# The expert's first matrix: a transfer inside on-chip memory, asked for by SyncE, in place of a copy on VectorE

## The diff under test

SyncE asks for a DMA transfer from `ewHL` to `w1c` for each pair, one pair ahead; the copy on VectorE is gone, and only that of the 128x4 biases (`b1c`) stays there. TensorE waits for the transfer's semaphore (`w1_loaded`, one for each place) and for the biases. On SyncE the loads of rows, before a sequence of their own that each time waits for the ring's slot (`zx_low`), are now asked for in the same loop, four pairs ahead of the loop's pair, behind the transfer of the next pair's matrix.

```diff
@@ -1881,6 +1881,7 @@
 
         def __init__(self, s, u, first):
             self.p, self.rep = TURN * s + u, TURN * first + u
+            self.times = TURN // 2 * s + u // 2 + 1
             self.next = TURN // HALF * s + (u + 1) // HALF + 1
 
     def steps(eng, body, cuts=CUTS):
@@ -1893,14 +1894,28 @@
 
         @block.sync
         def _(sp):
+            def standing(q, rep):
+
+                e = sp.value_load(m.tabi[0:1, ds(q, 1)], min_val=0, max_val=NE - 1)
+                if rep < NE:
+                    sp.wait_ge(sem.ew_low, 2 * (rep + 1))
+                if rep >= 2:
+                    sp.wait_ge(sem.eh_mm, KS * (q - 1))
+                e = apart(sp, e)
+                sp.dma_start(m.w1c[:, rep % 2].rearrange("p i k n -> p i (k n)").bitcast(F32),
+                             m.ewHL[:, ds(e, 1), :, 0:N1].rearrange("p o i n -> p (o i) n").bitcast(F32)).then_inc(sem.w1_loaded[rep % 2], 16)
+
             def rows(at):
-                if at.rep < NDUO:
+                if at.rep + 1 < NDUO:
+                    standing(at.p + 1, at.rep + 1)
+                if at.rep + HALF < NDUO:
                     for half in range(2):
-                        load_rows(sp, m, sem, z_rows, at.p, at.rep, half)
-            for q in range(2, TURN):
+                        load_rows(sp, m, sem, z_rows, at.p + HALF, at.rep + HALF, half)
+            standing(0, 0)
+            for q in range(2, HALF):
                 for half in range(2):
                     load_rows(sp, m, sem, z_rows, q, q, half)
-            steps(sp, rows, [1, GROUPS - 1, GROUPS])
+            steps(sp, rows)
 
         @block.gpsimd
         def _(pool):
@@ -1927,8 +1942,9 @@
                         last = nc.tensor.transpose(ps_z[:, rep % 2, k, ts(half, P)], m.zr[:, slot, ts(k, P)], m.ident[:])
                 last.then_inc(sem.zx_mm, 1)
 
-            def first(p, rep):
-                pe.wait_ge(sem.w1_copied, p + 1)
+            def first(p, rep, times):
+                pe.wait_ge(sem.w1_loaded[rep % 2], 16 * times)
+                pe.wait_ge(sem.b1_copied, p + 1)
                 pe.wait_ge(sem.zx_low, p + 1)
                 if rep >= 2:
                     pe.wait_ge(sem.ex_low, 2 * (p - 1))
@@ -1956,7 +1972,7 @@
                 if rep + 1 < NDUO:
                     turn_in(p + 1, rep + 1, at.next)
                 if rep < NDUO:
-                    first(p, rep)
+                    first(p, rep, at.times)
                 if within(rep - 1, 0, NDUO):
                     second(p - 1, rep - 1)
             turn_in(0, 0, 1)
@@ -2019,17 +2035,12 @@
                 nc.vector.tensor_tensor(m.ewHL[:, e, 1, part], m[f"ew{e}"][:, part], m.ewHL[:, e, 0, part].bitcast(F32), ALU.subtract)\
                   .then_inc(sem.ew_low, 1)
 
-            def standing(q, rep):
+            def b1_of(q, rep):
 
                 e = dve.value_load(m.tabi[0:1, ds(q, 1)], min_val=0, max_val=NE - 1)
                 if rep >= 2:
-                    dve.wait_ge(sem.eh_mm, KS * (q - 1))
                     dve.wait_ge(sem.ex_act, 2 * (q - 1))
-                if rep < NE:
-                    dve.wait_ge(sem.ew_low, 2 * (rep + 1))
                 nc.vector.tensor_copy(m.b1c[:, rep % 2], b1[:, ds(e, 1)].rearrange("p o k -> p (o k)")).then_inc(sem.b1_copied, 1)
-                nc.vector.tensor_copy(m.w1c[:, rep % 2].rearrange("p i k n -> p i (k n)"),
-                                      m.ewHL[:, ds(e, 1), :, 0:N1].rearrange("p o i n -> p (o i) n")).then_inc(sem.w1_copied, 1)
 
             def turned(q, rep, loads):
                 first = 2 * rep % RING
@@ -2073,12 +2084,12 @@
                     if rep + 1 < NE:
                         low(rep + 1, 0)
                         low(rep + 1, 1)
-                    standing(p + 1, rep + 1)
+                    b1_of(p + 1, rep + 1)
                 if rep < NDUO:
                     hidden(p, rep)
                 if within(rep - 1, 0, NDUO):
                     result(p - 1, rep - 1)
-            standing(0, 0)
+            b1_of(0, 0)
             turned(0, 0, 1)
             steps(dve, body)
 
@@ -2093,7 +2104,7 @@
 L3_SEMS = """pos_done zt_act scattered raw3_loaded r_loaded we_low h3a_mm x3_low h3a_act x4_sum sh_act z_low
 sh_mm before_done ye_act r_mm zt_mm rt_step hot_done rank_mm raw_low h3a_low e_mm sh_low s2_mm t3_mm raw_high
 x3_high we_high z_done z_high iota_done rank_const rt_exp xt_mm xt_act x4_stored rt_late tab_done tab_mm pad_done padded
-ew_high we_loaded pad_at ew_low eb_loaded zx_mm zx_high zx_low zw_kept w1_copied b1_copied eh_mm ex_act ex_low
+ew_high we_loaded pad_at ew_low eb_loaded zx_mm zx_high zx_low zw_kept b1_copied eh_mm ex_act ex_low
 eo_mm et_act eo_out added""".split()
 
 
@@ -2136,7 +2147,7 @@
     layer0(nc, m, d, sem)
     layer1(nc, m, d, sem)
     retire(nc, sem)
-    acquire(nc, sem, L2_SEMS + L3_SEMS, (("cw2_loaded", BPC), ("w3_loaded", 2), ("zr_loaded", 8), ("ew_loaded", 8)))
+    acquire(nc, sem, L2_SEMS + L3_SEMS, (("cw2_loaded", BPC), ("w3_loaded", 2), ("zr_loaded", 8), ("ew_loaded", 8), ("w1_loaded", 2)))
     layer2(nc, m, d, sem)
     z_rows = nc.dram_tensor("z_rows", (SPARE + NE * DUO, ZW), F32).ap()
     layer3_shared(nc, m, d, sem, z_rows, out)
```

## The program it belongs to

```python
flat = hidden.reshape(T, d)                      # T = 4096 tokens, d = 256
router_probs = jax.nn.softmax(flat @ router_w + router_b, axis=-1)
topk_probs, topk_idx = jax.lax.top_k(router_probs, TOP_K)          # TOP_K = 2
weights = jnp.zeros_like(router_probs).at[jnp.arange(T)[:, None], topk_idx].add(topk_probs)
...
h1 = jax.nn.gelu(jnp.einsum('td,edh->teh', flat, rw1) + rb1[None], approximate=False)   # E = 8, H = 512
expert_out = jnp.einsum('teh,ehd->ted', h1, rw2) + rb2[None]
mixed = jnp.einsum('ted,te->td', expert_out, weights)
return (shared_out + mixed).reshape(b, s, d)
```

## Where the time went without the edit

| | us |
|---|---|
| median of 3 runs | 1450.44 (1450.12 to 1452.72) |
| the profiled execution's own time | 1444.53 |
| its span in the profile | 1442.8 |
| busy: TensorE, VectorE, ScalarE, GpSimd | 1199.1, 894.9, 735.3, 461.9 |
| mean granted TensorE clock | 0.927 |

### Profiler output for the unedited kernel

The page is one execution under the profiler, slowest core; times in us unless marked ns, Lnnn a source line. Parts: engine busy times, 40 slices in busy tenths (PEclk is TensorE's granted clock), DMA queues, the critical chain, the costliest instruction groups (busy, mean ns, idle before and its releaser), DMA issues. The chain is left out here.

```text
span 1442.8 us, 22524 instructions
## 1 busy us (share of the span) xinstructions
PE 1199.1 (83%) x6327; PEld 911.5 (63%) x6328; DVE 894.9 (62%) x1695; ACT 735.3 (51%) x1448; POOL 461.9 (32%) x406
## 2 busy tenths in 40 slices
PE   3689997455967664899999699999999849999995
PEld 2543332122434442687888588888888748999995
DVE  2425447797989992544343565665665649777773
ACT  1324443564965451354353355444656249777773
POOL 2200000684336664300000213333223255555554
PEclk9999999686987876999999899999999969999998
DMA  5000000100001003313210400111003976555543
GB/s 197 1 0 1 0 1 1 58 0 0 0 16 43 0 0 111 123 59 90 85 58 0 81 1 30 45 45 44 32 11 103 233 275 153 89 88 83 87 72 40
DMA packets 79345, 85.06 MB, mean 59 GB/s; under 512 B 15404, under 2 KB 72228, under 8 KB 79140
## 3 DMA queue, kind: packets, MB, share of 16 engines
q1 hardware_dynamic: 56610, 52.08, 12.7%
q0 software_dynamic: 16608, 27.08, 9.4%
q10 hardware_dynamic: 6050, 4.99, 1.1%
HBM read 52.79 MB, written 31.33 MB: 58 GB/s over the span
## 5 line engine op out<-in xcount | busy, mean ns | idle before, releaser
L1914 POOL DMA_INDIRECT out<-eo,zw x78 | 134.0, 1718 | 116.1 <-DMA out<-eo,zw 96.3
L74 PE MATMUL ex_h<-zxH,w1c 128*128 128x256 f32 x624 | 123.7, 291 | 4.3 <-DVE w1c L2031 2.8
L74 PE MATMUL ex_o<-ewHL,exH 128*128 x624 | 114.0, 283 | 0.0
L74 PEld LDWEIGHTS ex_h<-zxH,w1c 128*128 128x128 f32 x624 | 101.4, 194 | 6.1 <-DVE w1c L2031 4.2
L1040 PE MATMUL l_o<-gH,w_out 128*128 128x512 f32 x128 | 68.4, 534 | 42.5 <-POOL gL L976 26.5
L1151 ACT ACTIVATE h2H__5181<-l_h,biases 128x512 fp32r<-128x512 f32 x64 | 44.1, 689 | 111.1 <-PE l_h L74 106.7
L1828 POOL CAST w2H<-we 128x512 fp32r x64 | 40.9, 660 | 181.3 <-PE l_e L74 174.7
L74 PEld LDWEIGHTS ex_o<-ewHL,exH 128*128 128x128 f32 x624 | 97.3, 192 | 0.0
L416 PE MATMUL l_h<-Y,cnw 128*128 128x512 f32 x192 | 89.4, 609 | 4.1 <-PEq L303 4.1
L74 PE MATMUL ex_h<-zxL,w1c 128*128 128x256 f32 x312 | 89.1, 286 | 0.0
L74 PE MATMUL ex_o<-ewHL,exL 128*128 x312 | 88.4, 283 | 0.0
(11 more groups left out here) (327 smaller groups left out, 3518.7 us busy)
## 6 DMA issues: line engine op xcount, KB each, us to landing
cw<-in_c_w SPq DMA_DIRECT2D x64, 256.0 KB, 3.0
zr<-z_rows SPq DMA_DIRECT2D x78, 129.0 KB, 2.1
z_rows<-pad SPq DMA_DIRECT2D x32, 258.0 KB, 5.6
ew<-in_ew POOLq DMA_DIRECT2D x12, 512.0 KB, 9.3
X<-in_xT SPq DMA_DIRECT2D x8, 512.0 KB, 11.3
out<-xt ACTq DMA_DIRECT2D x8, 512.0 KB, 3.3
cw<-in_c_wT SPq DMA_DIRECT2D x8, 256.0 KB, 7.2
raw_w<-in_f_w SPq DMA_DIRECT2D x2, 1024.0 KB, 6.3
```

Of the source, the lines that this page charges most:

```text
L74: last = nc.tensor.matmul(out, weights[a], data[b], start=start and n == 0, stop=stop and n == len(PARTS) - 1)
L1914: pool.indirect_dma_start(out, bass.IndirectOffsetOnAxis(ap=m.zw[:, t // 2 % KEPT, t % 2, 1:2].bitcast(I32), axis=0), m.eo[:, t % RING], N ...
```

## On the chip

Run time went up by 1.9%.

| | before | after |
|---|---|---|
| median, us | 1450.28 (1449.84 to 1452.72) | 1478.62 (1473.9 to 1481.9) |
| ratio | | 1.0189, 95% interval 1.0157 to 1.0222 |
| span of the profiled execution | 1442.8 | 1474.7 |
| busy, VectorE / GpSimd | 894.9 / 461.9 | 854.7 / 451.4 |

The account below looks back on a forecast made before the run. The prediction saw TensorE and GpSimd's chain of adding scatters at nearly the same pace in the steady part, not VectorE. It summed 20 us for steady pairs and 6 for early ones to 26, giving 1476 us, range 1448 to 1512.

Parts of the forecast that it names:

- The first term: Steady part of the expert stage: transfers delay scatters by about 0.6 us a pair over 33 pairs, 20 us.
- the second: First six pairs: the matrix is on TensorE's path, so the transfer costs 1 us a pair, 6 us in all.
- First pairs: First six pairs: a longer landing replaces the 1.24 us copy, VectorE is relieved; 1 us a pair counted, 6 in all.
- a relief of VectorE: First six pairs: VectorE, freed of the 1.24 us copy, was set against the longer landing, leaving 1 us a pair.
- the premise: Steady pairs: a 1 MB transfer is 2.9 us of all DMA engines; with the share already 0.53, the sum fills them.
- the price: Steady pairs: a scatter's landing gets 0.9 to 1.3 us later; after 0.35 paid back, about 0.6 us a pair.
- the steady term: 33 steady pairs: transfers delay GpSimd's adding scatters by about 0.6 us each, 20 us.
- The payback: Steady pairs: without VectorE's copy stretching a scatter, some 0.35 us, half of the stretch, are paid back.

## Review

### Why the total came out and its two terms did not

The prediction said 1476 us and 1478.62 were measured; the direction and the size held. It got there by 20 us for the steady pairs, where it saw the scatters, by which GpSimd adds the results to the output, delayed by the transfers, and 6 us for the first six pairs. The first term was far too high and the second far too low, so that the sum came so close was luck. **The main cause is the other one: the transfers of the first 8 pairs.** With those alone and the copy kept for the rest, the kernel took 1475.1 us against 1451.67, 23.4 us of the 28.3.

- **First pairs: the step that failed, mis-sized about fourfold.** That the matrix is on the path of the first pairs was right. The cost was put at 1 us a pair, with a relief of VectorE set against the longer landing; no number stood behind that 1 us. But in these pairs each expert is split only just before it is needed: the transfers of pairs 3, 5 and 7 were asked for some 0.12 us after the split ended, and a landing of some 5.5 us then stood where a copy of 1.24 had been. TensorE waited 3.2 to 3.5 us before pairs 3, 5 and 7 and longer before pairs 0 and 1, 24.7 us in all, where it had waited 2.8 for copies. No relief by VectorE shows: pairs 2 to 6 took 7.5 to 9.9 us each, before 6.7 to 7.1. A landing was not 6.3 us, as taken from an earlier load, but 12.51 us while the experts' loads held the DMA engines at a share of 1.04, and 5.4 to 5.8 us behind that. With the transfer for pairs 0 and 1 alone the kernel lost 8.0 us, with that for pairs 2 to 7 alone 14.2 us, so the expert loads are not the only reason.
- **A wait that is SyncE's, not the transfer's.** Pair 1's expert was split at 1183.21, but SyncE, busy with four loads of rows that the change puts ahead, asked for the transfer only at 1186.91. So up to 3.7 us of TensorE's 7.90 before this pair are a matter of order; no run asked earlier.
- **A cost that was not in the sum: TensorE's clock.** After a wait of 3.24 us the first 24 products of pair 3 took 4.63 us, with a mean granted clock of 0.63; in the steady part, without waits, they take 2.87 us at 1.00. The two levels are 1.2 GHz (0.50) and 2.4 GHz (1.00); a mean between them is a stretch at both. Four pairs (1, 3, 5 and 7) took 5.33, 4.63, 4.46 and 5.49 us instead of the 3.13 or so of early pairs before, some 7 us. The Trainium skill, "TensorE: Matmul & The Clock Gate", Part 1, says that the clock falls back to half when TensorE has been idle; the trace agrees: the mean granted clock of the products behind the waits of pairs 1, 3, 5 and 7 (7.90, 3.24, 3.46 and 3.33 us) was 0.53, 0.63, 0.66 and 0.50. Not every wait was followed by this: with the transfer for the first 8 pairs alone, the 24 products behind a wait of 2.40 us took 3.13 us at 1.00.
- **Steady pairs: the premise held, the price did not.** That a transfer is 2.9 us of all DMA engines, and that the sum fills them, came true: the share rose from 0.53 to 0.98 of 6.19 us a pair, 2.8 us. But TensorE kept its pace (40.00 busy of 40): a pair's matrix is then asked for 9.1 us before its first product. And the landing of a scatter, between 1270 and 1440 us, rose by only 0.4 us at the median, from 3.8 to 4.2 (longest 4.6 to 6.2), not by 0.9 to 1.3. With all transfers the last pair's scatter came 8.6 us behind TensorE's last product, before 6.4, only 2.2 us more. The sum also took the low end of its own estimate: 0.9 to 1.3 less 0.35 is 0.55 to 0.95 us a pair, and 0.6 went in; the middle would have given 25 us, not 20.
- **Yet the steady term was not nothing.** With the copy for the first 8 pairs and the transfer for the other 31, the kernel took 1461.37 us, 9.7 us over the kernel before, though TensorE's stage was 2.9 us shorter than before: the last pair's scatter came 14.6 us behind the last product, not 6.4. The three kernels with transfers in early pairs alone had 6.5 to 6.7. So steady transfers do delay the chain of scatters. Of the 9.7 us the profiled execution shows 5.3 in this stage. In the profiled execution with all transfers the scatters waited 55.9 us for results of the late TensorE, where before they had waited 8.3; yet at the ninth pair they lagged 17.1 us behind the pair's first product, against 18.0 with the copy for the first 8 pairs. So it is not how they enter the steady part that sets the two kernels apart, but a slip of some 5 us later on, in the second of the two alone.
- **The terms were summed as if they lay on one path.** That they do not is suggested and not shown: the early and the steady transfers cost 23.4 and 9.7 us alone, 33.1 in all, and 28.3 together, a difference no larger than the intervals of the runs.
- **The payback was real, and smaller.** The mean issue of a scatter fell from 1718 to 1604 ns, 0.11 us each or 0.23 a pair, against 0.35 counted. The Trainium skill, "SBUF — State Buffer", section "Who interferes with whom", says that of a VectorE copy in its two-port mode and a GpSimd instruction the first to issue holds the port pair that both use, and the other is blocked until it ends; the trace agrees: the issue at 1334.15 us of the kernel before, behind a copy that had begun at 1333.76, took 2.26 us, and issues without one took 1.55.

What stays open: why the scatters slip in bursts. With the transfer in pairs 8 to 38 they lost some 5 us over three pairs, whose second scatters took 5.5 to 6.3 us to land, and then ran at TensorE's pace again. That their phase against the transfers decides it is a guess from one trace; no run moved that phase.

### What to carry to other kernels

Here a transfer of 5.5 us in place of a copy of 1.24 kept TensorE's pace where the request stood a whole step ahead of the need, and even there it delayed other transfers (9.7 us). Look for the stretch in which the source is made just in time, and price the transfer there by its landing under the load of that moment. Ask also what the engine that makes the request has in front of it. A wait of TensorE can cost its own length and then the slower products behind it. Ask of each term whether it lies on the same path as the others before adding them.

### What was not expected of the hardware

A 1 MB transfer inside on-chip memory landed in 5.4 to 5.8 us at a DMA share of 0.8 to 0.9, and in 12.51 us at 1.04. The Trainium skill, "DMA: Bandwidth & Descriptors", section "Anatomy of one DMA — SWDGE (gpsimd) path", fits a transfer that GpSimd asks for as about 2.0 us fixed plus its bytes at 436 GB/s; by that 1 MB would take 4.4 us, an estimate from that page. The landings here, asked for by SyncE, were longer; none of them had the engines to itself, and no run shows what one alone would take.

With the DMA engines at a share of 0.98, TensorE's pace did not change, 6.19 us a pair before and after.
